# A fused mixer, attention and feed-forward kernel: another way to add the residual, and small steps moved between engines

### What is the reference?

```python
# mixer (256 rows)
k, v, q = (einsum('clh,dc->dlh', x, W) + b for W in ...)
ew, ek = exp(w_bias * local_mask), exp(k)
num, den = ew @ (ek * v), ew @ ek
y = sigmoid(q) * num / den
h = layernorm(y @ out_w + out_b + flat(x)) * g + b
# text (77 rows): embedding + position, a causal convolution, two softmax selections
h = concat([h, text])
# attention, causal, 16 heads of 16
a = normalise(h)
q, k, v = a @ Wq.T, a @ Wk.T, a @ Wv.T
h = h + softmax(mask(q k / 4)) v @ Wo.T
# feed-forward, hidden 768
f = normalise(h)
out = h + (silu(f @ Wg.T) * (f @ Wu.T)) @ Wd.T
```

### What does the change do?

- The residual and the output bias of the mixer were added in PSUM by 8 f32 matmuls with an identity. Now the residual is loaded a second time, by rows (`xf`, 256 KB), with the bias spread over all 128 partitions. GpSimd adds the two, TensorE writes the two banks with one bf16 matmul each, ScalarE copies the sum into the banks, and the output projection accumulates onto it.
- The fourth product of sigmoid and inverse denominator is made by VectorE; the zeros and ones of V are written by GpSimd after the first three.
- Tile 0 of the attention's normalisation is applied by ScalarE, with a bias that GpSimd computes.
- The first projections of tiles 1 and 2 are one product of 205 columns.
- ScalarE copies the second projections out of PSUM, and GpSimd, no longer VectorE, takes their low halves from the copy. The first transposed maxima wait for the copy, and no longer for the low halves.
- VectorE splits the maxima of the last pair itself; the reciprocals and the division of group 0 come after the maxima of the last pair, and turning group 1 comes behind the last shift of queries.

```diff
@@ read_out
-    return {"P": ("low_ready", 2 * pr + 2), "M": ("row_max", 2 * pr + f + 1),
+    return {"P": ("qk_copied", 2) if pr else ("low_ready", 2), "M": ("row_max", 2 * pr + f + 1),
@@ sync
             load(wb_sb[:, :, P:L], wbt[:, :, P:L], "loaded_wb_rest")
+            load(xf[:, :, :], x_rows, "loaded_xf")
@@ gpsimd
-            g.memset(res_w[0:F, :, :], 0.0).then_inc(s["ident_ready"], 1)
-            g.affine_select(out=res_w[0:F, :, :], in_=res_w[0:F, :, :], compare_op=ALU.not_equal, fill=1.0, base=0,
-                            pattern=[[0, H4], [-1, F]], channel_multiplier=1).then_inc(s["ident_ready"], 1)
+            for t in range(2):
+                g.tensor_tensor(xfb[:, t, :], xf[:, t, :], outb_sb[:, :], ALU.add).then_inc(s["xfb_ready"], 1)
+            pool.wait_ge(s["sg_ready"], 1)
+            for t, c in ((0, 0), (0, 1), (1, 0)):
+                gate(t, c)
+
             g.memset(V[:, :, :, :], 0.0).then_inc(s["zeros_ready"], 1)
...
-            pool.wait_ge(s["sg_ready"], 1)
-            for t in range(2):
-                for c in range(CH):
-                    gate(t, c)
...
+            inverse_root("att", 0, 1, ve_a, rs_a)
+            pool.wait_ge(s["att_rstd"], 1)
+            g.tensor_scalar(nmr[:, :], mv_a[:, 0, 0:1], rs_a[:, 0:1], -1.0, ALU.mult, ALU.mult) \
+                .then_inc(s["att_moved"], 1)
...
+            def low_halves_1():
+
+                for qk, (hi, lo) in enumerate(((q_hi, q_lo), (k_hi, k_lo))):
+                    pool.wait_ge(s["high_ready"], qk + 3)
+                    pool.wait_ge(s["qk_copied"], qk + 1)
+                    g.tensor_tensor(lo[:, 1, :], qk_copy[:, qk, :], hi[:, 1, :], ALU.subtract).then_inc(s["low_ready"], 1)
+
             for u in UNITS:
                 kind, pr, f = u
-                if kind == "M" and f == 1:
+                if kind == "M" and f == 1 and pr < HPAIRS - 1:
                     split_max(pr)
+                if u == ("M", 1, 1):
+                    low_halves_1()
@@ scalar
+            for t in range(2):
+                act.wait_ge(s["xfb_ready"], t + 1)
+                act.wait_ge(s["mixed_cleared"], t + 1)
+                a.copy(MIXED[t], xfb[:, t, :]).then_inc(s["input_there"], 1)
...
+            a.activation(xln[:, 0, :], resid[:, 0, :], ACT.Identity, bias=nmr[:, 0:1], scale=rs_a[:, 0:1]) \
+                .then_inc(s["first_applied"], 1)
...
                     a.copy(dst[:, pr, :], PAIRS[(0, 3)[pr]][:, 512 * qk:512 * qk + S]).then_inc(s["high_ready"], 1)
+                    if pr:
+                        a.copy(qk_copy[:, qk, :], PAIRS[3][:, 512 * qk:512 * qk + S]).then_inc(s["qk_copied"], 1)
@@ vector
+            v.tensor_tensor(gd[:, 1, P:2 * P], rden[:, 1, P:2 * P], sg[:, 1, P:2 * P], ALU.mult) \
+                .then_inc(s["last_gate"], 1)
...
-            att.apply(0, 1, resid[:, 0, :], xln)
...
+            def split_last_max():
+
+                pr = HPAIRS - 1
+                dve.wait_ge(s["row_max"], 2 * HPAIRS)
+                dve.wait_ge(s["mt_tr"], pr - 1)
+                m = mx[0:QT, pr, :, :]
+                hi, lo = (mhl[0:QT, pr % 2, :, :].rearrange("p t (e w) -> p t e w", e=2)[:, :, :, 3 + 4 * n]
+                          for n in range(2))
+                v.tensor_scalar(hi, m, -1.0 / BIG, None, ALU.mult).then_inc(s["last_hi"], 1)
+                dve.wait_ge(s["last_hi"], 1)
+                v.scalar_tensor_tensor(out=lo, in0=hi, scalar=BIG, in1=m, op0=ALU.mult, op1=ALU.add) \
+                    .then_inc(s["maxima_ready"], 3)
...
                     row_max(u, PAIRS[place(u)])
-                    if u == ("M", 1, 1):
-                        low_halves(1)
-                    if u == ("M", 6, 0):
-                        invert_sums(0)
                     if f == 1 and pr:
                         shift_queries(pr - 1)
                     if u == ("M", 5, 1):
                         turn_values(0)
-                    elif u == ("M", 6, 1):
-                        normalise(0)
                     elif u == ("M", 7, 1):
-                        turn_values(1)
+                        split_last_max()
+                        invert_sums(0)
                 elif u == ("X", HPAIRS - 1, 0):
                     shift_queries(pr)
+                    normalise(0)
+                    turn_values(1)
                     invert_sums(1)
@@ tensor
             denominators(0)
+            pe.wait_ge(s["ekv_ready"], 2)
+            for t in range(2):
+
+                mm(MIXED[t], ones[:, 0:P], ones[:, 0:MODEL], start=True, stop=True).then_inc(s["mixed_cleared"], 1)
             denominators(1)
-            pe.wait_ge(s["ekv_ready"], 2)
...
-            def input_and_bias(t):
-
-                for h in range(H4):
-                    mm(MIXED[t][:, F * h:F * h + F], xs[:, t, h, :], res_w[:, h, :], start=(h == 0), stop=False,
-                       skip_group_check=True)
...
             def mixer_out(t):
+                pe.wait_ge(s["input_there"], t + 1)
                 pe.wait_ge(s["y_ready"], t + 1)
...
-                last = project(PAIRS[0][:, 512 * qk:512 * qk + S], qk, 0, *TILES[n])
-                if n == 2:
+                last = project(PAIRS[0][:, 512 * qk:512 * qk + S], qk, 0, *((0, P), (P, S - P))[n])
+                if n:
...
@@ maxima_to_rows, first pair
-                    pe.wait_ge(s["low_ready"], 4)
+                    pe.wait_ge(s["qk_copied"], 2)
```

More of the change, by code:

```diff
@@ L87, in read_out, with build @@
     kind, pr, f = unit
-    return {"P": ("low_ready", 2 * pr + 2), "M": ("row_max", 2 * pr + f + 1),
+    return {"P": ("qk_copied", 2) if pr else ("low_ready", 2), "M": ("row_max", 2 * pr + f + 1),
             "T": ("exp_done", 3 * pr + 2 * f + 1)}[kind]
 FFN_ORDER = (2, 0, 1)
-def build(nc, x_mix, tokens, pos, wkvq, wbt, maskt, outw, outb, rows2,
+def build(nc, x_mix, x_rows, tokens, pos, wkvq, wbt, maskt, outw, outb, rows2,
           emb, convw, spos, wqkv_t, wo_t, select, shift_rows, key_rows, wgu, wd, out):
@@ L129, in build @@
         xs = sb("xs", [P, 2, H4, P])
-        res_w = sb("res_w", [P, H4, F])
+        xf = sb("xf", [P, 2, MODEL])
+        outb_sb = sb("outb_sb", [P, MODEL])
+        xfb = sb("xfb", [P, 2, MODEL])
         wkvq_sb = sb("wkvq_sb", [P, 3 * F])
@@ L153, in build @@
         xln = sb("xln", [P, 3, MODEL])
+        nmr = sb("nmr", [P, 1])
         xlnT = sb("xlnT", [P, CH, S])
+        qk_copy = sb("qk_copy", [P, 2, S])
         q_hi, q_lo, k_hi, k_lo = (sb(n, [P, CH, S], f16) for n in ("q_hi", "q_lo", "k_hi", "k_lo"))
@@ L206, in build @@
         XT = bank[3:6]
-        names = """loaded_tok loaded_x loaded_x_rest loaded_wkvq loaded_wb loaded_wb_rest loaded_mask loaded_outb
+        names = """loaded_tok loaded_x loaded_x_rest loaded_xf xfb_ready mixed_cleared input_there loaded_wkvq loaded_wb loaded_wb_rest loaded_mask loaded_outb
         loaded_pos loaded_conv loaded_spos loaded_rows loaded_key_rows
@@ L211, in build @@
         dve_consts mix_consts ew_ready
-        kv_mm q_mm ek_ready ekv_ready tq_ready sg_ready den_mm num_mm den_inverse gate_by_den y_ready mixout_mm
+        kv_mm q_mm ek_ready ekv_ready tq_ready sg_ready den_mm num_mm den_inverse gate_by_den last_gate y_ready mixout_mm
         mix_bn mix_aggr mix_eps mix_gain mix_rstd resid_ready text_step text_tr text_mm text_act
-        att_bn att_aggr att_eps att_rstd att_applied
-        xt_tr xt_copied xt_copied_last qk_mm high_ready low_ready stack_mm first_queries stacked
-        v_mm v_ready row_max_mm row_max maxima_ready
+        att_bn att_aggr att_eps att_rstd att_moved first_applied att_applied
+        xt_tr xt_copied xt_copied_last qk_mm high_ready qk_copied low_ready stack_mm first_queries stacked
+        v_mm v_ready row_max_mm row_max last_hi maxima_ready
         mt_tr shifted st_mm exp_done selected pv_mm values_turned sums_inverted normed joined oproj_mm hs_ready
@@ L274, in _ @@
             g.memset(ident[:, :], 0.0).then_inc(s["ident_ready"], 1)
-            g.memset(res_w[0:F, :, :], 0.0).then_inc(s["ident_ready"], 1)
-            pool.wait_ge(s["ident_ready"], 2)
+            pool.wait_ge(s["ident_ready"], 1)
             g.affine_select(out=ident[:, :], in_=ident[:, :], compare_op=ALU.not_equal, fill=1.0, base=0,
                             pattern=[[-1, P]], channel_multiplier=1).then_inc(s["ident_ready"], 1)
-            g.affine_select(out=res_w[0:F, :, :], in_=res_w[0:F, :, :], compare_op=ALU.not_equal, fill=1.0, base=0,
-                            pattern=[[0, H4], [-1, F]], channel_multiplier=1).then_inc(s["ident_ready"], 1)
             pool.wait_ge(s["loaded_tok"], 16)
@@ L297, in _ @@
                             pattern=[[-1, 3 * QT]], channel_multiplier=1).then_inc(s["consts_ready"], 1)
[L299 to L303, removed]
+            pool.wait_ge(s["loaded_outb"], 16)
+            pool.wait_ge(s["loaded_xf"], 16)
+            for t in range(2):
```

(54 more changed lines are left out.)

### What does the profiler show before the change?

How to read it: one execution, slowest core, us unless ns; L and a number is a source line. 1 busy time by engine, 2 the same in 40 slices (tenths; PEclk the granted TensorE clock), 3 DMA queues, 4 the chain that set the end, 5 groups by cost and what they waited for, 6 DMA issues and landing times.

```text
span 75.4 us, 1624 instructions; the slowest of 8 cores (73.8 to 75.4 us)
## 1 busy us (share of the span) xinstructions
PE 64.1 (85%) x534; PEld 42.0 (56%) x534; DVE 52.8 (70%) x201; ACT 30.1 (40%) x76; POOL 31.4 (42%) x87
## 2 busy tenths in 40 slices
PE   5996999974999988998798994987999499999910
PEld 2385699952359956853253453423663286777900
DVE  4710799089872258977979999976679966955750
ACT  0432730115211442445797663678000136864300
POOL 5179724225481000330667885787203500744400
PEclk9999999999569999999999999999999999999999
DMA  0749703986598751011111100000000000000014
GB/s 2 141 110 231 242 0 86 298 322 227 88 163 175 114 117 38 11 34 34 38 42 28 34 11 0 0 9 0 4 0 0 0 9 0 0 0 0 0 43 138
DMA packets 4222, 5.26 MB, mean 70 GB/s; under 512 B 1149, under 2 KB 3158, under 8 KB 4214
## 3 DMA queue, kind: packets, MB, share of 16 engines
q1 hardware_dynamic: 3438, 3.73, 16.8%
q0 software_dynamic: 320, 1.20, 9.3%
q10 hardware_dynamic: 456, 0.23, 1.3%
HBM read 5.48 MB, written 0.34 MB: 77 GB/s over the span
## 4 chain that ended last, share of the span: by engine, by line
PE 45%; DVE 25%; ACT 8%; DMA 7%; issue 6%; POOL 2%; SPq 2%; DVEq 1%; ACTq 0%
DVE masked L631 12%; PE banks L1078 8%; DMA wb_sb<-in_wbt 7%; PE banks L860 5%; PE banks L798 5%; PE banks L1094 5%; PE banks L775 5%; ACT probs L458 3%; PE banks L965 3%; PE banks L822 2%; PE banks L929 2%; DVE st_f L537 2%; SPq L229 2%; ACT KS L429 1%; DVE hs L709 1%
## 5 line engine op out<-in xcount | busy, mean ns | idle before, releaser
L631 DVE CUSTOM_DVE_ANT_0 masked<-banks,causal 111x111 bf16<-111x111 f32 (+2 forms) x48 | 15.7, 382 | 1.9 <-PE banks L929 1.9
L458 ACT ACTIVATE probs<-banks 128x666 f32<-128x666 f32 (+2 forms) x24 | 11.1, 510 | 3.8 <-PE banks L954 3.8
L353 POOL TENSOR_SCALAR_AFFINE_SELECT probs<-probs 128x256 f32<-128x256 f32 (+1 forms) x24 | 8.8, 386 | 4.8 <-ACT probs L458 4.4
L775 PE MATMUL banks<-const-bfloat16-1.0 128*128 128x512 bf16 x26 | 9.8, 522 | 0.8 <-PEq L1168 0.8
L360 POOL TENSOR_TENSOR hTl<-hh,hTh 128x333 f16<-128x333 f32 x5 | 4.0, 803 | 6.4 <-ACT hTh L478 6.3
L337 POOL TENSOR_SCALAR mhl<-mx 111x6 f16<-111x6 f32 x8 | 2.1, 258 | 10.2 <-DVE mx L631 10.0
L860 PE MATMUL banks<-xlnT,wqkv_sb 128*128 128x128 f32 (+1 forms) x48 | 6.3, 281 | 0.0
L965 PE MATMUL banks<-probs,V 128*32 128x333 f32 (+2 forms) x96 | 5.8, 344 | 0.4 <-ACT probs L458 0.4
L860 PEld LDWEIGHTS banks<-xlnT,wqkv_sb 128*128 128x128 f32 x48 | 5.7, 191 | 0.7 <-ACT xlnT L411 0.5
L954 PE MATMUL banks<-QS,KS 64*128 64x333 f16 (+2 forms) x48 | 4.9, 255 | 1.3 <-DVE QS L641 0.8
L1078 PE MATMUL banks<-xfl,wgu_sb 128*128 128x333 f16 x20 | 5.8, 306 | 0.0
(11 more groups left out here) (131 smaller groups left out, 134.4 us busy)
## 6 DMA issues: line engine op xcount, KB each, us to landing
wqkv_sb<-in_wqkv_t SPq DMA_DIRECT2D x1, 768.0 KB, 6.4
wgu_sb<-in_wgu POOLq DMA_DIRECT2D x1, 768.0 KB, 9.1
sel_sb<-in_select SPq DMA_DIRECT2D x1, 512.0 KB, 7.3
wd_sb<-in_wd POOLq DMA_DIRECT2D x1, 384.0 KB, 5.9
xs<-in_x_mix SPq DMA_DIRECT2D x2, 128.0 KB, 4.0
wb_sb<-in_wbt SPq DMA_DIRECT2D x2, 128.0 KB, 5.3
outw_sb<-in_outw SPq DMA_DIRECT2D x1, 256.0 KB, 4.8
rows_sb<-in_rows SPq DMA_DIRECT2D x1, 256.0 KB, 4.7
```

What stands on the lines that cost most here:

```text
L353: g.affine_select(out=blk, in_=blk, compare_op=ALU.is_ge, fill=0.0, base=0, pattern=[[0, 2], [1, rows]], channel_multiplier=-1).then_inc(s ...
L458: a.activation(probs[0:rows, pr, :, QOFF[kt]:QOFF[kt] + QW[kt]], pair[0:rows, :].rearrange("p (e w) -> p e w", e=2)[:, :, off:off + QW[kt] ...
L631: last = v.tensor_tensor_reduce(masked[0:QT, e, at:at + cols], pair[0:QT, 512 * e + off:512 * e + off + cols], causal[0:QT, 3 * QT - cols: ...
L775: mm(dst, ones[:, 0:P], ones, start=True, stop=True)
```

### How fast was the old version?

| | before |
|---|---|
| time, median of 3 runs | 76.91 us (76.65 to 78.81) |
| time of the profiled execution | 77.1 us |
| its span, slowest core (all: 73.8 to 75.4) | 75.4 us |
| PE busy | 64.1 us (85%) |
| DVE busy | 52.8 us (70%) |
| ACT busy | 30.1 us (40%) |
| POOL busy | 31.4 us (42%) |
| chain that ended last, by engine | PE 45%, DVE 25%, ACT 8%, DMA 7%, POOL 2% |

### What happened to the run time?

Change in run time: +4.0%.

| | before | after |
|---|---|---|
| time, median of 4 runs | 77.86 us (76.65 to 79.75) | 79.53 us (79.30 to 79.77) |
| ratio to the kernel before | 1 | 1.040 (95% interval 1.032 to 1.048) |
| time of the profiled execution | 77.1 us | 79.3 us |
| spans of its 8 cores | 73.8 to 75.4 us | 73.5 to 77.6 us |
| spans of cores with a mean clock of 0.99 or more | 73.8 to 74.3 us | 73.5 to 74.8 us |

The kernel became slower by 4.0%.

The account below looks back on a forecast made before the run. TensorE was taken to set the mixer's pace, and GpSimd's low halves to hold up attention's scores. The terms -1.4 - 0.2 + 1.3 - 0.4 - 0.4 = -1.1 us took 76.91 to 75.8 us, range 74.6 to 77.0 us.

Parts of the forecast that it names:

- the clock: Attention: TensorE's idle time at 33.6 to 35.1 us lowers its clock for the next scores; no term in the sum.
- the gain of all the other parts: Everything but the low halves: terms of -1.4 us (mixer), -0.2 us (205 columns), -0.4 and -0.4 us (end of attention, division).
- Low halves on GpSimd, 1.3 us lost: Attention: GpSimd's low halves end at about 35.1 us, pair 2's scores run 1.4 us later, and 1.3 us stays lost.
- the strongest way to the other side: Added load delays mask weights and TensorE's idle time lowers its clock: about 77.8 us; slower by over 2% had chance 0.05.
- Mixer, 1.4 us gained: Mixer: two bf16 matmuls, perhaps 0.3 us, replace eight matmuls holding the chain 1.73 us; 1.4 us off the path.
- One product of 205 columns, 0.2 us gained: First projections: one product saves weight loads but waits for the last tile; 0.2 us gained.
- Maxima of the last pair on VectorE, 0.4 us gained: End of attention: splitting the last maxima on VectorE, not GpSimd (48.77 to 49.65 us), before the transposes gains 0.4 us.
- Division out of the maxima, 0.4 us gained: Attention: group 0's reciprocal and division leave the stream of maxima (division alone 0.25 us of the chain); 0.4 us gained.

### Why was the prediction wrong?

The prediction was 75.8 us, 1.1 us faster than before; the kernel became 4.0% slower, outside the range.

**The main cause of the slowdown is the move of the second projections' low halves to GpSimd.** With that part alone, on the kernel before, the time was 79.78 us against 76.82 us; with it alone undone in the changed kernel, 76.03 us. It acts in two ways. Unit Q of pair 3 waits for both low halves, so TensorE idles 1.74 us, and a core at full clock loses 1.4 to 1.6 us. And after that idle stretch some cores are granted half of TensorE's clock for 7 us in attention, which costs such a core 2.2 us more. With the gap filled by seven needless matmuls and the delay kept, the ratio to the kernel before went from 1.040 to 1.009.

**The step that failed is the clock, which the sum held no term for; it cost 2.4 us.** The second miss is the gain of all the other parts, put at 2.4 us and measured at 0.8 us. As one chain of ratios to the kernel before, the parts are: 0.989 with the low halves put back on VectorE (0.8 us gained by the rest), 1.009 with them on GpSimd and the gap filled (1.5 us lost by the delay), 1.040 with the gap left open (2.4 us lost by the clock; the 1.040 was measured against other executions of the kernel before than the first two). The traces give nearly the same sizes by another way: 1.4 us for the delay and 2.2 us for a core that fell.

Point by point:

- *Low halves on GpSimd, 1.3 us lost.* The mechanism was right, down to the place of the wait: the low halves would end behind the splitting of pair 1's maxima and hold unit Q, and the scores of pair 2 behind it, 1.4 us later. From the first scores of pair 0 to the scores of pair 2 it was 7.50 us in the changed kernel and 6.10 us with the low halves put back on VectorE: 1.40 us. That VectorE, nearly full afterwards, would make little of it good was right too: with this part alone moved, it took 14.61 us from there to the last row maxima, exactly as before, so nothing came back.
- *The clock.* This is the step that failed. The prediction named the fall of the clock after TensorE's idle time as the strongest way to the other side, but put even that outcome at 77.8 us and gave slower by over 2% a chance of 0.05. The fall came in that place, on 2 of 8 cores of the profiled execution, and in every one of the six executions of the changed kernel at least two cores have a mean clock of 0.96 or less. As the time is that of the slowest of 8 cores, a fall on any of them is enough. The idle stretch should have been taken as a cost of its own with a high chance. The trace of before had a warning: on cores 1 to 4 the granted clock is 0.50 for 3 to 4 us between 17 and 23 us, after the loosely filled stretch of the mixer and text (on core 1 TensorE was busy 1.33 us in 16 to 18 us).
- *Mixer, 1.4 us gained.* Near in its own stage. From the first matmul of the averages to the first output projection a core took 5.48 us before (8.24 to 13.72 us) and 3.97 us after (8.31 to 12.28 us): 1.5 us less. With the low halves put back on VectorE a core took 4.31 us there (8.28 to 12.59 us), 1.2 us less; there VectorE waited 0.96 us for the second half of the mixer weights. What was missed is the start: the mean over the 8 cores of the first matmul of the averages went from 8.15 to 8.50 us, and the latest from 8.71 to 9.59 us. In all three kernels with the 256 KB load the means are 8.50 to 8.59 us, in both without it 8.09 and 8.15 us. That the load, with the wider bias, delays the mixer weights fits this, and the prediction had named it as a danger, but it was not tried alone.
- *One product of 205 columns, 0.2 us gained.* The rows show no gain. The high half of the queries began 1.34 us earlier than before (22.70 against 24.04 us), that of the keys only 1.08 us (23.40 against 24.48 us), and the first scores wait for the keys: TensorE idles 0.50 us for the copy of the last tile, then the keys come behind the whole product of the queries. This part was not tried alone.
- *Maxima of the last pair on VectorE, 0.4 us gained.* Next to nothing came of it. The split maxima were there at 48.06 us, but the transposes wait their turn on TensorE behind scores by key that wait for ScalarE's exp, and started at 48.42 us. From the reading of the last row maxima to the transposes it was 1.10 us before and 1.06 us after: a second wait stood close behind the one removed.
- *Division out of the maxima, 0.4 us gained.* From the scores of pair 2 to the reading of the last row maxima it was 14.61 us before and 14.28 us after: 0.33 us gained. With the low halves put back on VectorE it was 14.28 us as well, and with only the low halves moved 14.61 us, so this gain belongs to the other parts; among them the division is the one that left this stretch, but it was not tried alone.

For a core at full clock the steps cancel, which is why it gained nothing: 1.13 us ahead at the first scores of pair 0, 1.59 us lost up to the scores of pair 2 (1.40 by the low halves, 0.19 by other parts, where the cause stays open), 0.33 and 0.04 us gained after that, which leaves it 0.09 us behind at the last transposed maxima (48.42 against 48.33 us).

The Trainium skill ("TensorE: Matmul & The Clock Gate", Part 1: The HAM clock gate) says that the hardware sets the array's clock by how busy TensorE has been, at 1.2 or 2.4 GHz. The traces agree: on the slowest core after, the granted clock stands at 0.50 or 1.00 of full speed (0.50 in 38 to 42 us; the 0.57 of 36 to 38 us and the 0.73 of 42 to 44 us are means over stretches that hold a change), and the kernel with TensorE kept busy in the gap showed no fall in attention in its profiled execution.

### What carries over to other kernels?

Moving work to an idle engine pays only if no wait that others stand behind ends later for it: list every wait on the semaphore it raises, not only the one that was relaxed, and see what stands in order behind the waiting instruction. An idle stretch of TensorE can cost its length (here 1.4 us of 1.74) and, on some cores, the clock of the next microseconds; when a program's time is that of its slowest core, count that loss in full, and where the delay can't be removed, try filling the gap with matmuls on constants, which here won back 2.4 us. Before a step on the chain is shortened, look for the wait that ends next after it: that one bounds the gain.

### What did the runs show of the hardware?

- In attention the clock fell not in the idle stretch but behind it. On core 3 after, TensorE worked again from 33.97 us at full clock, and the granted clock fell at about 36.3 us, when the stretch was already over by 2.3 us; it then stayed at 0.50 for about 7 us, though TensorE was busy for 1.88 to 2.00 us of each 2.00 us.
- Equal cores do not fall alike. Cores 0 and 4 after have the idle stretch at the same time, to 0.01 us (both end it at 32.69 us), and TensorE is busy 0.95 us in 30 to 32 us and 1.02 us in 32 to 34 us on both; core 0 fell at about 35.1 us, core 4 not at all. In the kernel before core 1, with TensorE busy 1.33 us in 16 to 18 us, fell at about 18.7 us, and core 6, with 1.03 us, kept its clock. What decides it stays open.
- What the falls went with in time: a mean clock of 0.954 against 1.000 went with 2.2 us on core 0 after against core 4 (76.2 and 74.0 us), and in the kernel with only the low halves moved cores 3 and 6, at 0.952, took 2.5 and 2.1 us more than core 0. The shorter fall before attention (mean 0.977) went with 0.6 and 1.0 us in the kernel with the low halves back on VectorE (cores 1 and 5 against core 0).
